# A vision tower kernel: class-token work placed between the last projection tiles

### What is the reference?

```python
# h: 128 images x 196 tokens x 192, after pooling, channel embedding and ReLU attention
x = _layernorm(h)
cls_tokens, patch_tokens = x[:, :6], x[:, 6:]
patch_out = gelu(patch_tokens @ fc1_w.T + fc1_b) @ fc2_w.T + fc2_b          # 192 -> 768 -> 192
gate_in, gate_w = _l2norm(cls_tokens), _l2norm(gate_pair)
gate_logits = einsum('bnd,nrd->bnr', gate_in, gate_w) + balance_bias        # 6 class tokens, 2 routes
route_probs = softmax(gate_logits); chosen_route = argmax(route_probs)
hid_all = gelu(einsum('bnd,ahd->bnah', cls_tokens, atom_in_w) + atom_in_b)  # 5 atoms, 192 -> 768
route_candidates = einsum('bnrh,nrdh->bnrd', sh_pair, route_out_w) + atom_out_b[dst]
cls_out = chosen_cand * chosen_w
return h + concatenate([cls_out, patch_out], axis=1)
```

### What does the change do?

The gate arithmetic is cut into five parts placed at slots of VectorE's list, the power, Exp, the transposes with their copies and the first atom's inner layer at slots of the other engines. The load of the gate vectors is issued at slot 782 and has a semaphore of its own. The transposes and the inner layers use other PSUM banks (those of attention), and the two buffers of the inner layer's result are laid so that the first lies where block 47's hidden values were. The candidates stay behind the list.

```diff
+GATE_SLOTS = (792, 796, 802, 810, 813)
+NORM_SLOT, EXP_SLOT = 803, 811
+CT_SLOT, CH_SLOT, GATE_SLOT = 803, 811, 782
...
-        c_hid = [hid32[:, i * MT * 3 * 128:(i + 1) * MT * 3 * 128].rearrange("p (m n) -> p m n", m=MT) for i in range(2)]
+        c_hid = [hid32[:, i * MT * BT:i * MT * BT + MT * 3 * 128].rearrange("p (m n) -> p m n", m=MT) for i in (1, 0)]
...
-        CT_PARTS = [(s_ps[0], 0, 0, 4), (s_ps[1], 0, 4, 2), (f_ps[0], 1, 0, 4), (f_ps[1], 1, 4, 2)]
+        CT_PARTS = [(s_ps[0], 0, 0, 0, 4), (s_ps[1], 0, 0, 4, 2), (s_ps[1], 256, 1, 4, 2), (y_ps, 0, 1, 0, 4)]
+        CH_BANKS = (g_ps, k1_ps)
...
# SP
+                if s == GATE_SLOT:
+                    sp.wait_ge(h2_full, 2 * NBLK)
+                    sp.dma_start(gate_w, d["gate"].partition_broadcast(128).rearrange("p (n e) -> p n e", e=EMB)).then_inc(gate_in, 16)
...
-            sp.wait_ge(h2_full, 2 * NBLK)
-            sp.dma_start(gate_w, d["gate"].partition_broadcast(128).rearrange("p (n e) -> p n e", e=EMB)).then_inc(cls_w_in, 16)
...
# GpSimd
-            pool.wait_ge(cls_v, CLS_SS)
-            p.tensor_tensor(nrm[:, :], ss[:, :], half_c[:, :], ALU.pow).then_inc(cls_pow, 1)
+                if s == NORM_SLOT:
+                    pool.wait_ge(cls_v, CLS_SS)
+                    p.tensor_tensor(nrm[:, :], ss[:, :], half_c[:, :], ALU.pow).then_inc(cls_pow, 1)
...
# ScalarE, in the loop over slots
+                if s == EXP_SLOT:
+                    act.wait_ge(cls_v, CLS_LG)
+                    a.activation(pr[:, :, :], lg[:, :, :], ACT.Exp).then_inc(cls_exp, 1)
+                if s == CT_SLOT:
+                    copy_columns()
+                if s == CH_SLOT:
+                    act.wait_ge(fc2_full, NT * (NBLK - 1))
+                    hidden_gelu(0)
...
             act.wait_ge(fc2_full, NTILE)
+            for at in range(1, NATOM):
+                hidden_gelu(at)
...
# TensorE, in the loop over slots
+                if s == CT_SLOT:
+                    class_columns()
+                if s == CH_SLOT:
+                    pe.wait_ge(ct_set, 1)
+                    pe.wait_ge(cls_w_in, 16 * 7)
+                    pe.wait_ge(relu1_set, SLOTS // 2)
+                    pe.wait_ge(g_split, NU)
+                    atom_hidden(0)
...
# TensorE, behind the loop
-            pe.wait_ge(cls_out, class_dmas(NBLK))
-            pe.wait_ge(relu0_set, SLOTS)
-            pe.wait_ge(o_set, 2 * NBLK)
...
-            pe.wait_ge(ct_set, len(CT_PARTS))
-            pe.wait_ge(cls_w_in, 16 * 8)
...
-            atom_hidden(0)
...
# VectorE, at the end of each slot
+                for at, part in zip(GATE_SLOTS, (square_x, square_gates, gate_products, gate_logits, gate_weights)):
+                    if s == at:
+                        part()
```

More of the change, by code:

```diff
@@ L62 @@
 FC1_BANK = (0, 1, 0, 0, 1, 0)
-BIG = 2.0 ** 60
+GATE_SLOTS = (792, 796, 802, 810, 813)
+NORM_SLOT, EXP_SLOT = 803, 811
+CT_SLOT, CH_SLOT, GATE_SLOT = 803, 811, 782
 SRC = [[n // 2, 3 + n % 2] for n in range(NCLS)]
@@ L375, in vit_tower_kernel @@
         cls_w_in = sem("cls_w_in")
+        gate_in = sem("gate_in")
         cls_v = sem("cls_v")
@@ L603, in copy_v, with copy_columns, hidden_gelu @@
                 ins.then_inc(v_set, 1)
+            def copy_columns():
+                act.wait_ge(y_full, NIMG)
+                act.wait_ge(ct_full, 1)
+                for ps, c, k, n0, nn in CT_PARTS:
+                    ins = a.activation(cx_t[0:EH, k, n0:n0 + nn, :],
+                                       ps[0:EH, c:c + nn * 128].rearrange("p (n b) -> p n b", n=nn), ACT.Copy)
+                ins.then_inc(ct_set, 1)
+            def hidden_gelu(at):
+                n = 128 * len(ATOM_TOKENS[at])
+                if at >= 2:
+                    act.wait_ge(cand_full, CANDS_BEFORE[at - 1])
+                for m in range(MT):
+                    u = at * MT + m
+                    act.wait_ge(ch_full, u + 1)
+                    a.activation(c_hid[at % 2][:, m, 0:n], CH_BANKS[u % 2][:, 0:n], ACT.Gelu,
+                                 bias=b_in[:, u:u + 1]).then_inc(ch_set, 1)
             act.wait_ge(memory_set, 2)
@@ L662, in _ @@
                         patch_sums(n, first)
[L665 to L669, removed]
-            act.wait_ge(fc2_full, NTILE)
[L671 to L682, removed]
+            act.wait_ge(fc2_full, NTILE)
+            for at in range(1, NATOM):
+                hidden_gelu(at)
         @block.tensor
@@ L862, in fc2, with class_columns, atom_hidden, atom_candidates @@
                 ins.then_inc(fc2_full, 1)
+            def class_columns():
+                pe.wait_ge(cls_out, class_dmas(NBLK))
+                pe.wait_ge(relu0_set, SLOTS)
+                pe.wait_ge(y_lo_set, NIMG)
+                for ps, c, k, n0, nn in CT_PARTS:
+                    for j in range(nn):
+                        ins = nc.tensor.transpose(ps[0:EH, c + j * 128:c + (j + 1) * 128], cx[:, n0 + j, k * EH:(k + 1) * EH],
+                                                  ident32[:, :])
+                ins.then_inc(ct_full, 1)
+            def atom_hidden(a):
+                toks = ATOM_TOKENS[a]
+                n = 128 * len(toks)
+                step = toks[1] - toks[0]
+                for m in range(MT):
+                    u = a * MT + m
+                    if u >= 2:
+                        pe.wait_ge(ch_set, u - 1)
+                    for k in range(2):
+                        ins = mm(CH_BANKS[u % 2][:, 0:n], a_in[:, k, a * HID + m * 128:a * HID + (m + 1) * 128],
+                                 cx_t[0:EH, k, toks[0]:toks[-1] + 1:step, :], start=k == 0, stop=k == 1)
+                    ins.then_inc(ch_full, 1)
+            def atom_candidates(a):
+                pe.wait_ge(ch_set, (a + 1) * MT)
+                for j, n in enumerate(ATOM_TOKENS[a]):
+                    u = CANDS_BEFORE[a] + j
+                    r = 0 if a < 3 else 1
+                    if u >= 2:
+                        pe.wait_ge(cand_tmp, u - 1)
+                    for m in range(MT):
+                        w = a_out_early[:, m, :] if m < MT // 2 else a_out_late[:, m - MT // 2, :]
+                        ins = mm(s_ps[u % 2][:, 0:EMB], c_hid[a % 2][:, m, j * 128:(j + 1) * 128],
+                                 w[:, DST[n][r] * EMB:(DST[n][r] + 1) * EMB], start=m == 0, stop=m == MT - 1)
+                    ins.then_inc(cand_full, 1)
             products = {"h2": h2_rows, "xt": x_columns, "ut": u_columns, "w": w_rows, "pt": p_columns}
@@ L1101, in residual, with link @@
                                        ALU.mult, ALU.add).then_inc(o_set, 1)
+            done = [0]
+            def link(ins):
+                done[0] += 1
+                ins.then_inc(cls_v, 1)
+                dve.wait_ge(cls_v, done[0])
+            def square_x():
+                dve.wait_ge(cls_out, class_dmas(NBLK))
+                dve.wait_ge(y_full, NIMG)
+                link(v.tensor_tensor(gate_tmp[:, 0:NCLS, :], cx[:, :, :], cx[:, :, :], ALU.mult))
+                link(v.tensor_reduce(ss[:, 0:NCLS], gate_tmp[:, 0:NCLS, :], AX.X, ALU.add))
@@ new lines, in square_gates @@
+            def square_gates():
+                dve.wait_ge(gate_in, 16)
+                link(v.tensor_tensor(gate_tmp, gate_w, gate_w, ALU.mult))
+                link(v.tensor_reduce(ss[:, NCLS:3 * NCLS], gate_tmp, AX.X, ALU.add))
+                assert done[0] == CLS_SS
+            def gate_products():
+                by_route = gate_tmp.rearrange("p (n r) e -> p n r e", r=2)
+                link(v.tensor_tensor(by_route, cx[:, :, :].unsqueeze(2).broadcast_to([128, NCLS, 2, EMB]),
+                                     gate_w.rearrange("p (n r) e -> p n r e", r=2), ALU.mult))
+                link(v.tensor_reduce(lg[:, :, :].rearrange("p n r -> p (n r)"), gate_tmp, AX.X, ALU.add))
@@ new lines, in gate_logits @@
+            def gate_logits():
+                dve.wait_ge(cls_pow, 1)
+                dve.wait_ge(cls_w_in, 16 * 7)
+                link(v.tensor_scalar(nrm[:, :], nrm[:, :], 1e-12, None, ALU.max))
+                link(v.reciprocal(nrm[:, :], nrm[:, :]))
+                flat = lg[:, :, :].rearrange("p n r -> p (n r)")
+                link(v.tensor_tensor(flat, flat, nrm[:, NCLS:3 * NCLS], ALU.mult))
+                link(v.tensor_tensor(lg[:, :, :], lg[:, :, :], nrm[:, 0:NCLS].unsqueeze(2).broadcast_to([128, NCLS, 2]), ALU.mult))
+                link(v.tensor_tensor(flat, flat, bal[:, :], ALU.add))
+                link(v.tensor_tensor(gs[:, 0, :], lg[:, :, 0], lg[:, :, 1], ALU.max))
+                link(v.tensor_tensor(lg[:, :, :], lg[:, :, :], gs[:, 0, :].unsqueeze(2).broadcast_to([128, NCLS, 2]), ALU.subtract))
+                assert done[0] == CLS_LG
@@ new lines, in gate_weights @@
+            def gate_weights():
+                dve.wait_ge(cls_exp, 1)
+                link(v.tensor_tensor(gs[:, 1, :], pr[:, :, 0], pr[:, :, 1], ALU.add))
+                link(v.reciprocal(gs[:, 2, :], gs[:, 1, :]))
```

(12 more changed lines are left out.)

### What did one profiled run look like?

How to read it: one execution, slowest core, us unless ns; L and a number is a source line. 1 busy time by engine, 2 the same in 40 slices (tenths; PEclk the granted TensorE clock), 3 DMA queues, 4 the chain that set the end, 5 groups by cost and what they waited for, 6 DMA issues and landing times.

```text
span 1512.1 us, 49035 instructions
## 1 busy us (share of the span) xinstructions
PE 1378.7 (91%) x17854; PEld 1050.2 (69%) x17854; DVE 1276.7 (84%) x2751; ACT 1152.0 (76%) x3152; POOL 1094.0 (72%) x1132
## 2 busy tenths in 40 slices
PE   7177999999999999999999999999999999999978
PEld 3145677777777777777777777777777777787667
DVE  2889998999989989989899999999999989887242
ACT  1257888878888888988888888888898888876531
POOL 3565978878778888787887977888788787753410
PEclk9988999999999999999999999999999999999999
DMA  7677776777777767777677777776777877660010
GB/s 257 266 291 258 240 259 226 250 250 247 250 242 258 267 231 248 251 258 267 229 245 249 254 256 239 236 268 235 249 251 245 273 232 245 241 189 19 23 53 16
DMA packets 89892, 342.70 MB, mean 227 GB/s; under 512 B 9897, under 2 KB 37559, under 8 KB 89336
## 3 DMA queue, kind: packets, MB, share of 16 engines
q1 hardware_dynamic: 89656, 339.56, 66.6%
HBM read 318.48 MB, written 19.86 MB: 224 GB/s over the span
## 4 chain that ended last, share of the span: by engine, by line
PE 52%; DVE 20%; issue 13%; ACT 12%; POOL 2%; DMA 1%; DVEq 0%; ACTq 0%; SPq 0%; POOLq 0%
PE f_ps L688 25%; PE y_ps L688 11%; PE s_ps L688 6%; DVE st L1032 5%; DVE g_stack L1026 4%; DVE pooled L1058 3%; PE g_ps L688 3%; ACT unused L581 2%; DVE st L1038 2%; PE k_ps L688 2%; ACT xhat L646 2%; PE m_ps L688 2%; ACT gelu L568 2%; ACT hid L569 2%; DVE y_t L1048 2%
## 5 line engine op out<-in xcount | busy, mean ns | idle before, releaser
L479 POOL TENSOR_TENSOR x_ring<-x_ring 128x768 f32<-128x768 f32 x294 | 533.4, 1820 | 41.1 <-DMA x_ring<-in_x 40.5
L1032 DVE SCALAR_TENSOR_TENSOR st<-s_ps,mask_k 128x392 f32<-128x392 f32 x768 | 424.8, 553 | 38.2 <-PE s_ps L688 37.5
L532 POOL TENSOR_TENSOR hid<-gelu,hid 128x512 f16<-128x512 f32 x294 | 339.3, 1162 | 42.4 <-ACT hid L569 42.3
L688 PE MATMUL f_ps<-w_hi,hid 128*128 128x192 f16 x2352 | 322.9, 246 | 0.7 <-issue 0.6
L688 PE MATMUL f_ps<-w_lo,hid 128*128 128x192 f16 x1176 | 289.2, 246 | 0.0
L560 ACT ACTIVATE g_hi<-g_ps 128x392 f16<-128x392 f32 x384 | 190.4, 496 | 116.1 <-PE g_ps L688 114.6
L1058 DVE TENSOR_REDUCE pooled<-x_ring 128x6 f32<-128x768 f32 x294 | 275.4, 939 | 2.9 <-POOL x_ring L479 2.8
L1026 DVE SCALAR_TENSOR_TENSOR g_stack<-g_hi,neg_lo,g_ps 128x392 f16<-128x392 f16 x384 | 234.5, 611 | 33.7 <-ACT g_hi L560 33.0
L688 PE MATMUL s_ps<-g_stack,p_stack 128*128 128x196 f16 x1536 | 254.0, 251 | 9.6 <-DVE st L1032 8.6
L581 ACT ACTIVATE unused<-x_ring 128x256 f16<-128x256 f32 x588 | 236.3, 409 | 3.7 <-DMA x_ring<-in_x 3.7
L688 PE MATMUL f_ps<-x_hi,w_hi 128*128 128x512 f16 x588 | 223.9, 381 | 4.5 <-ACT hid L569 4.1
(11 more groups left out here) (173 smaller groups left out, 2283.8 us busy)
## 6 DMA issues: line engine op xcount, KB each, us to landing
x_ring<-in_x SPq DMA_DIRECT2D x392, 768.0 KB, 5.8
out<-o_tok SPq DMA_DIRECT2D x49, 384.0 KB, 7.3
x_ring<-in_a_in_t SPq DMA_DIRECT2D x2, 1440.0 KB, 12.1
cx<-xhat SPq DMA_DIRECT2D x124, 4.5 KB
ch<-h_tok SPq DMA_DIRECT2D x124, 4.5 KB
a_out_early<-in_a_out_t SPq DMA_DIRECT2D x1, 1440.0 KB, 18.4
a_out_late<-in_a_out_t SPq DMA_DIRECT2D x1, 1440.0 KB, 20.2
y_t<-in_gate SPq DMA_DIRECT2D x1, 1152.0 KB, 6.1
```

Source lines behind the costliest of these rows:

```text
L479: p.tensor_tensor(w[:, :, 0:PIX // 2], w[:, :, 0:PIX // 2], w[:, :, PIX // 2:PIX], ALU.add).then_inc(x_halved, 1)
L532: p.tensor_tensor(hid[:, b % 2, 1, m, :], gelu32[:, n % GELU_RING, :], hid[:, b % 2, 0, m, :], ALU.subtract).then_inc(hid_set, 1)
L688: return nc.tensor.matmul(o, lhs_t, rhs, start=start, stop=stop)
L1032: v.scalar_tensor_tensor(st0[:, s % S0_RING, :], s_ps[s % 2][:, 0:2 * TOK], 0.0, mask_k0[:, :], ALU.max, ALU.mult).then_inc(relu0_set, 1)
```

### How long did it take before?

| what | before |
|---|---|
| time, median of 3 | 1515.09 us (1514.32 to 1515.47) |
| the profiled execution's own time | 1513.93 us |
| its span | 1512.1 us |
| TensorE busy, share of the span | 91% |
| VectorE busy | 84% |
| ScalarE busy | 76% |
| GpSimd busy | 72% |
| TensorE granted clock, 1440 to 1450 us | 1.00 |
| TensorE granted clock, 1450 to 1460 us | 0.83 |
| TensorE busy, 1440 to 1450 us | 4.62 of 10 us |

### Faster or slower?

The kernel needs nearly the same time, 0.34% less.

The changed kernel takes 1510.54 us (median of 8 runs, 1507.37 to 1511.48) against 1515.24 us (median of 8 runs, 1513.7 to 1518.7). The ratio is 0.9966, 95% interval 0.9955 to 0.9977. The kernel is faster by 0.34%, 4.7 us.

What follows compares the result with a forecast made beforehand. The prediction took TensorE to set the end: 16.3 us leave the tail, 11.3 are put in ahead of the last four tiles, net gain 5.0, giving 1509.8 us, 8 times in 10 between 1506.3 and 1513.2.

Steps and rivals of the forecast that it cites:

- 7.26 between the last tile and the first class product: At the end: TensorE's gap from 1443.15 to 1450.41 us, until the gate vectors land, goes: 7.26 us less.
- 7.1 for the inner layer of atom 0 and the half-clock stretch: At the end: only atom 1's inner layer stays, about 5.2 us instead of 12.29 for both: 7.1 less.
- 1.9 for the reload of the Gelu table: At the end: the table reload that holds atom 2 goes, with its waits 1.9 us.
- The squares of the class rows in front of block 46's last residual: On VectorE, squaring and summing class rows delays the residual the next block's second chunk waits for: about 2.2 us.
- The transposes: Ahead of the last four tiles: twelve transposes, about 1.5 us, fall partly into a wait and cost 1.2 us.
- Atom 0's inner layer with its standing for Exp and the table: Ahead of the last four tiles: inner layer 5.2 us, plus about 2.7 stalled behind Exp and a table reload.
- The long gate operations and the power: Ahead of the last tiles: the long gate operations and the power on GpSimd fit between the residuals.
- its unfavourable case: Late class rows or gate load stall VectorE before the residuals, work slips some 7 us, clock falls once more: 1517 us.
- the forecast net of 5.0: Whole kernel: net gain 5.0 us, up to 5.5 by the times followed step by step.

### Why was the prediction right?

The prediction was 1509.8 us with a range of 1506.3 to 1513.2; measured were 1510.54 us against 1515.24 before, a ratio of 0.9966 (0.9955 to 0.9977).

**The main cause of the outcome.** In the kernel before, the gate vectors were asked for behind the last output store, and TensorE stood 5.04 us for them with nothing else left to do; the first products after that ran partly at a granted clock of 0.50. The early load removes both. With nothing but the load of the gate vectors issued earlier, and all class work left at the end, the kernel took 1509.91 us, a ratio of 0.9963 (0.9950 to 0.9976): as much as the whole change. From the first projection chunk of block 47 to the end that kernel was 5.78 us shorter than before, the whole change 2.87 and 4.54 us in two traces. By these traces the rest of the change, the arithmetic and the inner layer between the tiles, put in ahead of the last tiles at least what it took off the end. That run also took the load out of TensorE's wait. By the rows of before that would give 1.7 us alone (an estimate), since Exp and the reload behind it would still wait for the late gate vectors; it was not run by itself.

**What goes from the end.** The prediction counted 16.3 us: 7.26 between the last tile and the first class product, 7.1 for the inner layer of atom 0 and the half-clock stretch, 1.9 for the reload of the Gelu table. The traces have 15.58 (65.77 us behind the last tile before, 50.19 after). The first two terms came as counted: atom 1 follows the last tile directly and takes 5.24 us, against 12.29 for both. The third was too large: before, atom 2's inner layer took 6.49 us with the reload in it and takes 5.21 now, so it was worth 1.28 us, the load alone.

**What is put in ahead.** The prediction counted 11.3 us, the first of two traces of the changed kernel has 12.71. Its parts were:

- The squares of the class rows in front of block 46's last residual, 2.2 us. TensorE's next projection chunk started at 1424.51 us instead of 1422.02, and 0.26 of that was there before block 47's first projection chunk: 2.2, as forecast.
- The transposes, 1.2 us: they took 1.31 in the chain. But by the end of block 47's tiles the delay was 4.01 us, not 3.4. Here a term was missing: the standing of 2.08 us is followed by a stretch at a granted clock of 0.50, in which nine matmuls start 0.43 us apart instead of 0.22. The clock alone costs 1.7 us there, and waits of TensorE for ScalarE that the delay swallows give about 1 back. With the squares moved out from in front of that residual the stretch was gone, and atom 0's inner layer began 3.31 us sooner.
- Atom 0's inner layer with its standing for Exp and the table, 7.9 us: 8.8 in the first trace. The standing was as described, residual, seven small operations, Exp at 1441.43, a table load of 1.28 us, first Gelu at 1442.96. The half clock is in it again: the last 16 matmuls took 5.41 us in this trace and 3.71 in a second trace of the same kernel, where it did not fall. Without these 1.7 us it is 7.1, so the 7.9 was 0.8 too large for a kernel at full clock. With Exp put behind atom 0's six Gelus the inner layer took 5.25 us, and that kernel 1508.31 us.
- The long gate operations and the power fit between the residuals, and they did: VectorE had been idle 1.77 and 2.09 us before the next two residuals. In the one other order that was tried, the gates' squares first and the class rows' squares later, they did not: three of the seven small operations ran beside GpSimd work that had queued behind the power and took 2.95 us instead of 0.51. Atom 0's inner layer began 3.31 us sooner, but its first Gelu came at the same time (37.12 us behind block 47's first projection chunk, against 37.24), TensorE stood 5.59 us for it, and the kernel took 1513.09 us.

So the main path was right: what leaves the end, what is put in ahead, and which waits stand there. The missing term is the half clock, which the prediction kept for its unfavourable case: 1.7 us behind the first standing, in all four traces of kernels with the squares in front of that residual, and 1.7 behind the second in one of two traces. The term for the reload was too large by 0.6, and that for atom 0's inner layer with its standing by 0.8. By the two traces of the changed kernel the stretch from block 47's first chunk to the end is 2.87 and 4.54 us shorter than in the one trace of before, while the timed runs say 4.7. That the forecast net of 5.0 lies so near to this is partly luck: what it left out and what it counted too large go against each other. The prediction also did not say that one of the three things it took from the path, the wait for the load, gives the whole gain by itself.

The Trainium skill, page TensorE: Matmul & The Clock Gate, section What's actually happening, says that the array's clock is gated between 1.2 and 2.4 GHz by how busy it has lately been, and that the number of slow matmuls varies from run to run of one kernel. The traces agree on both: granted clock 0.50 or 1.00, and after standings of 2.39 and 2.40 us once with a slow stretch and once without.

The Trainium skill, page ScalarE: Activation LUTs, section What ACT_TABLE_LOAD costs, gives 1283 ns for a table load and about 2.66 us for a whole switch with its drain. The load agrees, the whole switch does not: here it took 1.32 us, and that is what counts for this kernel. ScalarE's timeline of after:

```profile
1441.43 0.21 ACT L686 ACTIVATE pr<-lg 128x12 f32<-128x12 f32 x1 [2.15 <-DVE lg L1166]
1441.66 1.28 ACT L627 ACT_TABLE_LOAD   x1
1442.96 0.47 ACT L627 ACTIVATE hid<-g_ps,b_in 128x256 f32<-128x256 f32 x1
```

The 1.32 us are from the end of Exp at 1441.64 to the start of the Gelu at 1442.96.

**What stays open.** The best of these kernels (the gate load alone, Exp behind the Gelus, the inner layer back at the end) lie at 1509.91, 1508.31 and 1508.91 us, with overlapping intervals; which one is fastest was not settled. How much of the gain from the early load comes with TensorE's wait for it taken out is only estimated. How often the second slow stretch comes was not counted either.

### What carries over to other kernels?

Before work is moved into a busy stretch, look at what the idle engine at the end waits for: here it was one load, which TensorE's products did not even read, and issuing it earlier was worth the whole gain. Work moved between the tiles of the engine that sets the end is not hidden but only put elsewhere (here the inner layer of atom 0 cost 8.8 us there and 5.24 at the end), and each new wait in front of that engine costs its length and perhaps a stretch at half clock. A function of another table should stand where no matmul waits for the function that follows it, on both of its sides: the reload comes with the next Gelu, wherever that is.

### What did the runs show of the hardware that was not expected?

- A standing of TensorE of 2.08 us was followed by a granted clock of 0.50, in each of the four traces that have it; one of 2.4 us in one trace of two; those of 5.04 us (before) and 5.59 us (the swapped squares) in the one trace of each.
- The power of 128x18 elements on GpSimd took 3.22 us in four traces and 5.59 us in three (before, the gate load alone, the swapped squares). In those three, VectorE's product of class rows and gates (two operands, 2.56 us) had started 0.04 us before the power; in the four others it started 1.2 us behind it. That the 2.37 us between them are a wait for this product fits its 2.56 us, but was not tried.
- Operations of VectorE on 12 to 18 columns took 1.11, 0.77 and 1.07 us while GpSimd worked, against 0.17 in the changed kernel with GpSimd idle; the reciprocal among them kept its 0.27. The Trainium skill, page SBUF — State Buffer, section SBUF: two separate sides, says that VectorE and GpSimd share a pair of ports: whichever starts first, a GpSimd operation or one of VectorE that runs a two-port mode or reads two operands there, holds the pair for the whole instruction, and the other waits. That two of the slow ones read two operands, and that the reciprocal is not among them, agrees with it. Not everything does: in the changed kernel the product of class rows and gates, two operands as well, took its usual 2.55 us from 1432.22 us on, while GpSimd's power ran from 1431.01 to 1434.23 (spans on GpSimd are rough).
